# Two feed-forward blocks in one kernel: the fourth tile's transposes placed inside a gate product, high halves first in the next one, the first tile normalised on VectorE, the last tile stored in halves

### Which function is being tuned?

```python
def attn(x, w_gate, w_up, w_down):                     # block A
    s = silu(einsum('bsh,ih->bsi', x, w_gate))
    _, idx = top_k(-abs(s), I // 2)                    # the smaller half, per token
    s = s with s[idx] = 0
    s = s * einsum('bsh,ih->bsi', x, w_up)
    return einsum('bsi,hi->bsh', s, w_down)

def ffn(x, gate_Wq, ..., down_zero):                   # block B
    Wg, Wu, Wd = dequantize(...)                       # (nibble - zero) * scale, groups of 64
    g = einsum('bsh,ih->bsi', x, Wg)
    u = einsum('bsh,ih->bsi', x, Wu)
    return einsum('bsi,hi->bsh', silu(g) * u, Wd)

x = x + layernorm(attn(layernorm(x), ...))
x = x + layernorm(ffn(layernorm(x), ...))
```

### What does the change do?

In each batch the transposes of the fourth tile move from behind the fourth gate group into it, ahead of its block 3. The first group on the columns of tiles 2 and 3 waits for their high halves only; it runs its 16 products with the high half of x first, then waits for the low halves and runs the other 8. At the start, VectorE normalises tile 0 itself, the transposes of tile 1 move into the first product ahead of its block 4, and VectorE's order around them changes. At the end, the statistics of the last tile's first half are taken earlier, and its rows are normalised, added and stored in two halves of 512 columns.

```diff
@@ gpsimd
                 for t in range(BT):
                     rstd(norm(b, 2 * BT + t), t)
-                    pool.wait_ge(out_ready, b * BT + t + 1)
-                    pool.dma_start(out[b * BT + t], Y[:, t, :]).then_inc(out_stored[t], 16)
+                    if b * BT + t < NT - 1:
+                        pool.wait_ge(out_ready, b * BT + t + 1)
+                        pool.dma_start(out[b * BT + t], Y[:, t, :]).then_inc(out_stored[t], 16)
+            for n, cols in enumerate((slice(0, D // 2), slice(D // 2, D))):
+                pool.wait_ge(out_ready, NT + n)
+                pool.dma_start(out[NT - 1][:, cols], Y[:, BT - 1, cols]).then_inc(out_stored[BT - 1], 16)
...
@@ scalar
             chunk_magnitude(0)
-            x_norm(0)
             chunk_high(0, first_half)
             x_high(0)
@@ vector
             x_front(0)
-            x_scale(0)
+            dve.wait_ge(rstd_ready, 1)
+            then(nc.vector.tensor_scalar(rx[:, 0:1], rs[:, 0:1], XS, None, ALU.mult))
+            nc.vector.tensor_scalar(x_slot[0], x_slot[0], mv[:, 0, 0:1], rx[:, 0:1], ALU.subtract, ALU.mult)\
+                .then_inc(xs_ready, 1)
             chunk_scales(0)
             x_front(1)
+            chunk_low(0, 0)
             x_scale(1)
-            chunk_low(0, 0)
             x_low(0)
             chunk_low(0, 1)
...
+                def last_rows():
+
+                    t, y, h = BT - 1, Y[:, BT - 1, :], D // 2
+                    dve.wait_ge(bank_free[t], group(b, 18) + 1)
+                    nc.vector.bn_stats(st[:, t, 6:12], y[:, h:D]).then_inc(last_stats, 1)
+                    dve.wait_ge(last_stats, 2)
+                    then(nc.vector.bn_aggr(mv[:, t, :], st[:, t, :]))
+                    nc.vector.tensor_scalar(mv[:, t, 1:2], mv[:, t, 1:2], EPS, None, ALU.add).then_inc(var_ready, 1)
+                    dve.wait_ge(rstd_ready, norm(b, 2 * BT + t) + 1)
+                    dve.wait_ge(x1_full, 16 * (b * BT + t + 1))
+                    for cols in (slice(0, h), slice(h, D)):
+                        then(nc.vector.tensor_scalar(y[:, cols], y[:, cols], mv[:, t, 0:1], rs[:, t:t + 1],
+                                                     ALU.subtract, ALU.mult))
+                        nc.vector.tensor_tensor(y[:, cols], y[:, cols], x1_row[:, cols], ALU.add).then_inc(out_ready, 1)
...
+                    if b == NB - 1 and t == 1:
+                        dve.wait_ge(bank_free[BT - 1], group(b, 16) + 1)
+                        nc.vector.bn_stats(st[:, BT - 1, 0:6], Y[:, BT - 1, 0:D // 2]).then_inc(last_stats, 1)
...
@@ tensor
-            def products(bank, lhs, rhs, blocks, at, width, rows_last=P, before=None):
+            def products(bank, lhs, rhs, blocks, at, width, rows_last=P, before=None, low_last=None):
+
+                terms = [(kb, ((0, 0), (0, 1)) if low_last else ((0, 0), (0, 1), (1, 0))) for kb in range(blocks)]
+                if low_last:
+                    terms += [(kb, ((1, 0),)) for kb in range(blocks)]
                 n = 0
-                for kb in range(blocks):
+                for i, (kb, parts) in enumerate(terms):
                     if before:
                         before(kb)
+                    if i == blocks:
+                        low_last()
                     m = rows_last if kb >= blocks - 2 else P
-                    for hx, hw in ((0, 0), (0, 1), (1, 0)):
+                    for hx, hw in parts:
...
                 def first_split(kb):
+                    if kb == 4:
+                        x_transposed(1)
                     if kb % 4 == 0:
                         pe.wait_ge(split_lo, 1 + kb // 4)
...
             x_transposed(0)
             pe.wait_ge(scales_ready, 1)
-            x_transposed(1)
...
                 loaded(load_gu(b, 0))
-                for first in range(2):
-                    for t in (2 * first, 2 * first + 1):
-                        n = tp_x(b, t)
-                        pe.wait_ge(lo_done[n % 2], n // 2 + 1)
-                    for n in range(4):
-                        bank, g = gu_group(b, n)
-                        pe.wait_ge(bank_free[bank], g)
-                        last = gate_up(n, first * 2 * P, 2 * P)
-                        if first:
-                            last.then_inc(mm_done[bank], 1)
-                        if first == 0 and n % 2:
-                            x1_transposed(2 + n // 2)
+                for t in range(2):
+                    n = tp_x(b, t)
+                    pe.wait_ge(lo_done[n % 2], n // 2 + 1)
+                for n in range(4):
+                    def fourth_rows(kb):
+                        if kb == 3:
+                            x1_transposed(3)
+
+                    bank, g = gu_group(b, n)
+                    pe.wait_ge(bank_free[bank], g)
+                    gate_up(n, 0, 2 * P, fourth_rows if n == 3 else None)
+                    if n == 1:
+                        x1_transposed(2)
+                for n in range(4):
+                    def low_rows():
+                        for t in (2, 3):
+                            place = tp_x(b, t)
+                            pe.wait_ge(lo_done[place % 2], place // 2 + 1)
+
+                    if n == 0:
+                        for t in (2, 3):
+                            place = tp_x(b, t)
+                            pe.wait_ge(hi_done[place % 2], place // 2 + 1)
+                    bank, _ = gu_group(b, n)
+                    gate_up(n, 2 * P, 2 * P, None, low_rows if n == 0 else None).then_inc(mm_done[bank], 1)
```

More of the change, by code:

```diff
@@ L279, in build @@
         hb_hi, hb_lo = sem("hb_hi"), sem("hb_lo")
+        last_stats = sem("last_stats")
         out_ready, out_stored = sem("out_ready"), sems("out_stored", BT)
@@ L551, in _ @@
                     rstd(norm(b, 2 * BT + t), t)
-                    pool.wait_ge(out_ready, b * BT + t + 1)
-                    pool.dma_start(out[b * BT + t], Y[:, t, :]).then_inc(out_stored[t], 16)
+                    if b * BT + t < NT - 1:
[4 more added lines that the diff above has]
+                pool.dma_start(out[NT - 1][:, cols], Y[:, BT - 1, cols]).then_inc(out_stored[BT - 1], 16)
             for t in range(BT):
-                pool.wait_ge(out_stored[t], 16 * NB)
+                pool.wait_ge(out_stored[t], 16 * (NB + (t == BT - 1)))
         @block.scalar
@@ L585, in x_norm @@
                 u, x = t % BT, x_slot[t % 8]
-                act.wait_ge(norm_ready, t + 1)
+                act.wait_ge(norm_ready, t)
                 nc.scalar.activation(x, x, ACT.Identity, scale=rx[:, u:u + 1], bias=nb[:, u:u + 1]).then_inc(xs_ready, 1)
@@ L1181, in _ @@
                         start_pair(q + 2, t - 2)
-                out_rows(BT - 1)
+                    if b == NB - 1 and t == 1:
+                        dve.wait_ge(bank_free[BT - 1], group(b, 16) + 1)
+                        nc.vector.bn_stats(st[:, BT - 1, 0:6], Y[:, BT - 1, 0:D // 2]).then_inc(last_stats, 1)
+                if b < NB - 1:
+                    out_rows(BT - 1)
+                else:
+                    last_rows()
         @block.tensor
@@ L1299, in x1_transposed, with gate_up @@
                     transposes(tp_x(b, t), lambda k: rows[:, k, :], KB)
-                def gate_up(n, at, width):
+                def gate_up(n, at, width, before=None, low_last=None):
                     load = load_gu(b, n // 4)
@@ L1306, in gate_up @@
                     return products(bank, lambda hx, hw, kb, m: w[:, hw, kb, cols],
-                                    lambda hx, hw, kb, m: xT_b[:, hx, kb, at:at + width], KB, at, width)
+                                    lambda hx, hw, kb, m: xT_b[:, hx, kb, at:at + width], KB, at, width, before=before,
+                                    low_last=low_last)
                 for c, t in DOWN_A:
```

### What did one profiled run look like?

One profiled execution on the slowest core, in us unless ns is written; L12 is line 12 of the kernel. 1 busy time (PEld: TensorE's weight loads), 2 busy tenths in 40 slices (PEclk: granted clock), 3 DMA queues, 4 the chain that ended last, 5 costly groups with the idle time before them and its releaser, 6 DMA issues.

```text
span 2892.0 us, 45463 instructions
## 1 busy us (share of the span) xinstructions
PE 2821.8 (98%) x19848; PEld 1958.2 (68%) x19848; DVE 2020.6 (70%) x2767; ACT 1282.2 (44%) x1306; POOL 295.5 (10%) x297
## 2 busy tenths in 40 slices
PE   7999999998989999999999999999999999999998
PEld 5666666665656886446898544898744689854477
DVE  7588786988879586887987698888689794221102
ACT  6343443884774453456453545626355542011100
POOL 1000000335436200000000000000000000000000
PEclk9999999999999999999999999999999999999999
DMA  5667776555545525233343332343423234232222
GB/s 195 195 247 259 253 247 235 186 198 217 178 140 214 207 96 206 110 130 122 132 161 142 152 148 106 121 173 117 193 99 144 110 128 161 85 113 106 96 112 99
DMA packets 83111, 458.05 MB, mean 158 GB/s; under 512 B 6880, under 2 KB 29664, under 8 KB 57056
## 3 DMA queue, kind: packets, MB, share of 16 engines
q1 hardware_dynamic: 66016, 393.27, 37.4%
q0 software_dynamic: 16896, 61.87, 5.5%
HBM read 347.11 MB, written 108.00 MB: 157 GB/s over the span
## 4 chain that ended last, share of the span: by engine, by line
PE 84%; DVE 6%; DMA 5%; ACT 3%; issue 2%; POOL 0%; SPq 0%; ACTq 0%; POOLq 0%; DVEq 0%
PE psum L1202 82%; DMA wgu_dram<-weights 3%; PE psum L1192 2%; DVE search_rows L965 2%; ACT y_rows L623 1%; DVE rows L911 1%; DVE search_rows L1007 1%; DVE candidates L975 0%; DMA rows<-in_wd_a 0%; DVE weights L903 0%; POOL y_rows L536 0%; ACT y_rows L581 0%; DVE weights L842 0%; ACT rows L609 0%; DMA search_rows<-s_dram 0%
## 5 line engine op out<-in xcount | busy, mean ns | idle before, releaser
L1202 PE MATMUL psum<-weights,transposed 128*128 128x256 f16 (+2 forms) x14592 | 1839.7, 289 | 21.1 <-ACT y_rows L617 21.1
L1202 PEld LDWEIGHTS psum<-weights,transposed 128*128 128x128 f16 (+1 forms) x14592 | 1429.7, 98 | 418.2 <-ACT y_rows L617 26.2
L1202 PE MATMUL psum<-transposed,weights 128*128 128x512 f16 (+1 forms) x4608 | 917.9, 362 | 9.7 <-issue 9.7
L1202 PEld LDWEIGHTS psum<-transposed,weights 128*128 128x128 f16 x4608 | 452.3, 98 | 472.8 <-issue 10.3
L623 ACT ACTIVATE junk<-search_rows,candidates 128x2752 uint8<-128x2752 f32 x192 | 496.0, 2583 | 226.7 <-DVE candidates L975 189.3
L965 DVE TENSOR_SCALAR_CACHE_REDUCE junk<-search_rows,candidates 128x2752 uint8<-128x2752 f32 x186 | 572.3, 3077 | 4.3
L1116 DVE SCALAR_TENSOR_TENSOR y_rows<-psum,hb_scales,y_rows 128x512 f32<-128x512 f32 x88 | 66.0, 750 | 310.0 <-PE psum L1202 309.8
L617 ACT ACTIVATE y_rows<-psum,unscales 128x344 f32<-128x344 f32 x256 | 134.4, 540 | 275.9 <-PE psum L1202 271.3
L511 POOL TENSOR_TENSOR rstd<-mean_var,minus_half 128x1 f32<-128x1 f32 x64 | 35.5, 554 | 1839.3 <-DVE mean_var L814 1839.3
L536 POOL TENSOR_TENSOR y_rows<-y_rows,weights 128x344 f32<-128x344 f32 x128 | 185.2, 1459 | 262.9 <-ACT y_rows L617 237.3
L623 ACT ACTIVATE y_rows<-search_rows,candidates 128x2752 uint8<-128x2752 f32 x64 | 165.4, 2585 | 63.8 <-DVE candidates L975 53.2
(11 more groups left out here) (116 smaller groups left out, 1460.0 us busy)
## 6 DMA issues: line engine op xcount, KB each, us to landing
weights<-wgu_dram SPq DMA_DIRECT2D x44, 2048.0 KB, 7.8
weights<-wda_dram SPq DMA_DIRECT2D x16, 2816.0 KB, 11.0
weights<-wdb_dram SPq DMA_DIRECT2D x16, 2816.0 KB, 9.6
s_dram<-y_rows POOLq DMA_DIRECT2D x32, 688.0 KB, 8.8
search_rows<-s_dram SPq DMA_DIRECT2D x16, 1376.0 KB, 8.2
weights<-s_dram SPq DMA_DIRECT2D x32, 688.0 KB, 4.6
su_dram<-y_rows POOLq DMA_DIRECT2D x32, 688.0 KB, 8.9
rows<-su_dram SPq DMA_DIRECT2D x16, 1376.0 KB, 12.1
```

The costliest lines, as they stand in the source:

```text
L1202: last = nc.tensor.matmul(PS[:, 4 + bank, at:at + width], lhs(hx, hw, kb, m), rhs(hx, hw, kb, m), start=n == 0, stop=n == 3 * blocks - 1)
```

### What were the times without the change?

| what | value |
|---|---|
| time, median of 3 runs | 2897.62 us (2896.25 to 2899.68) |
| the profiled execution | 2893.73 us, span 2892.0 us |
| TensorE matmuls busy | 2821.8 us, 98% |
| VectorE busy | 2020.6 us, 70% |
| ScalarE busy | 1282.2 us, 44% |
| mean granted TensorE clock | 0.994 of full speed |
| chain of waits that ended last | TensorE 84%, VectorE 6%, DMA 5%, ScalarE 3% |

### What did the forecast say?

The prediction took TensorE to bound the kernel, busy 2821.8 of 2892.0 us. Its terms, 9.7 + 0.5 + 1.7 = 11.9 us, took 2897.6 to 2885.7 us, with a range of 2882.5 to 2890.0.

### What happened to the run time?

New time over old: 0.9958, so close to no change.

The change takes 2886.55 us (median of 6 runs, 2884.41 to 2889.45) where the kernel before, on the same chip, takes 2896.93 us (6 runs): 10.4 us less by the medians, whose quotient is 0.9964. The ratio estimated from all these runs is 0.9958, with a 95% interval of 0.9947 to 0.9968 (9.3 to 15.4 us less). The profiled execution has a span of 2887.7 us and a mean granted clock (the clock that TensorE was given, as a share of its full speed) of 0.992. From there to TensorE's last product it rounds to 1.00 in both.

What follows compares the result with a forecast made beforehand.

Steps and rivals of the forecast that it cites:

- the hole in the gate stage: Gate stage: one wait of up to 2.4 us in each of four batches, 9.7 us together, all on the path.
- The step that failed: Gate stage: TensorE bounds the kernel, so idle time taken from it comes off the end, counted as 9.7 us.
- The cover of the wait: Gate stage: 15 matmuls and 16 high-half products, 3.4 us of work, cover a 2.4 us chain.
- The strongest way to the other side: Gate stage: transposes wait for a tile with 0.7 us slack, delaying searches; about 2899 us, no chance of its own.
- The end: Kernel's end: statistics leave the tail, extra instructions give some back, and the last transfer is halved; 1.7 us less.
- The statistics that left: Kernel's end: the first half's statistics leave the tail, saving 0.69 us.
- the guessed 1.2: Kernel's end: of 6.5 us from the last transfer's issue to the end, halving its size removes 1.2 us.
- The start: Kernel's start: normalising on VectorE, some 0.81 us, replaces ScalarE's 1.24 us; with later VectorE work, 0.5 us less.

Runs made afterwards that it cites:

- The longest: The kernel before, with ScalarE copying the fourth tile's high half twice so that each batch's hole grows: 2904.64 us (10 runs), ratio 1.0021.

### Why the forecast of 11.9 us less came close, and where its terms missed

**The main cause is the hole in the gate stage.** TensorE stood still 2.42 us in each of the four batches, because the low half of the fourth tile, which the next product needed, was made by ScalarE and VectorE in turn behind the tile's transposes. With the transposes moved into the group of products before, and the products of the high halves taken first in the next one, it waits no more. With this part alone the kernel took 2884.14 us against 2899.75, 10.1 to 18.3 us less; with the start and the end changed but not this part it took 2900.28 us, no difference that could be measured.

**The forecast sized this term at 9.7 us, the idle time; it measured 13.7 us.** That is the difference of the traces from the first transposes of h, the input of block A's down product, to TensorE's last product: 1911.74 us before and 1898.08 after. The step that failed is that idle time was the whole price. 9.7 us of it are the four waits. Another 3.3 us come from the granted clock: behind the holes of two of the four batches it averaged some 0.6 and 0.84 of full speed in the first two stretches of 3 us, and there the same 1980 products took 320.38 us instead of 318.71. Without the hole every batch is at full speed there. A sign of it stood in the trace of before: the first 9 products behind the first hole took 1.56 us, and the same 9 take 1.15 us in the kernel after. The last 0.6 us, 0.16 in each batch, stay unexplained; they are gained only where TensorE does not wait at all: with a wait of 0.83 us left in each batch, the batches were longer by that wait and these 0.16 us.

That the sum came within 1.5 us of the 10.4 us between the medians is in part luck. The gate stage gave 4.0 us more than forecast, the end 0.9 us less and the start about 0.5 us less; and the medians show 4.0 us less than the gate stage and the end gained in the traces.

**That the clock follows the hole, and not chance, was tried by the length of the hole.** A hole of 0.8 us was followed by a full clock in four of four batches, one of 2.42 us by a lower clock in two of four (the same two in the two kernels that have it), and one of 3.48 us in four of four, also in the batch whose DMA engines were idle. Each kernel was traced in one execution. The longest made the four batches 6.34 us longer in the trace, of which the idle time itself is 4.2. There the clock fell inside the hole, 0.4 to 0.8 us ahead of the next product, and cost 1.3 to 1.4 us a batch; behind 2.42 us it fell 0.5 to 0.6 us after the next product had begun, and cost 1.67 us. The Trainium skill, TensorE: Matmul & The Clock Gate, Part 1, describes two states, 1.2 GHz when TensorE has been idle and 2.4 GHz when it is busy; the trace agrees, with 0.50 granted in the idle end of the kernel and 1.00 under products. What makes the clock fall behind the same 2.42 us in one batch and not in the next is not shown by these runs.

**The cover of the wait was sized rightly.** The forecast had 15 products behind the transposes and 16 of high halves ahead of the first low one, against a chain of 2.4 us, and the tile ready 0.7 us ahead of its transposes. In the trace it was ready 0.5 us ahead, and nothing waited. The difference is a slip of the forecast: it wrote 0.109 us a product from 5.40 us for 48, which would be 0.1125, as the 5.40 us include the end of the last product. Counted from the start of these 48 at 1108.98 us, at 0.109 us each, the 33 of them ahead of the moved transposes end at 1112.58, 0.54 us behind the tile at 1112.04. With the transposes moved but the order of the halves as before, 0.83 us were left in each batch; 2.42 us less 15 products of 0.109 us is 0.78, where 0.7 had been expected. The strongest way to the other side, a tile that is late inside an open group, did not come about.

**The end was over-sized: 1.7 us forecast, 0.76 measured** (11.78 to 11.02 us behind TensorE's last product). The statistics that left saved 0.6 us of the 0.69 forecast. But half tiles cost more than half, 0.55 us to normalise against 0.81 for a whole one and 0.69 to add against 1.23, and gave back 0.4 us instead of 0.2. And the last store landed 2.3 us behind its issue instead of 2.9 us, so that half the bytes took off 0.6 us and not the guessed 1.2. The Trainium skill, SBUF — State Buffer, The DMA setup-cost knee, says that each transfer carries a roughly fixed cost that does not shrink with its size; this agrees with the 2.3 us that half the size still took.

**The start gained nothing that shows, where 0.5 us was forecast.** The transposes of tile 0 do begin 0.66 us sooner, counted from the first statistics of the rows (3.56 against 4.22 us). From those statistics to the start of the unbroken products at 82 to 83 us, though, it is 74.28 and 74.91 us in the two kernels with the new start and 74.28 to 75.14 us in the four with the old one. The spread comes from the first products: with the old start the first 24 took 4.91 to 5.77 us, where 24 took 3.66 us later on, and the four totals differ by just these amounts. What sets their speed is not shown (the granted clock reads 1.00 there), and a gain of 0.5 us is lost in it. Two things in the trace also work against the change; how much each took is not shown. VectorE's split of the first weights now runs beside the second tile's reciprocal square root on GpSimd, which took 1.89 us instead of 0.55, and VectorE then waited 0.45 us for it. And the transposes of tile 1 now stand inside the first product, ScalarE's copy of them waits there, and its normalising of tile 2 stands behind that copy, so that TensorE waited 0.49 us for tile 2. The Trainium skill, SBUF — State Buffer, Who interferes with whom, says that VectorE and GpSimd share one pair of ports under an exclusive lock; the trace agrees in that the square root ended 0.4 us behind the split. No run took the one apart from the other.

**The median moved by 10.4 us, less than the 14.4 us that the two traces show from the first transposes of h on** (13.66 and 0.76). Where the rest went is not shown. The stretch ahead of them, in which memory stores and searches are on the path, ended at 968.5 to 974.7 us in the four traces with the old start and at 973.7 and 978.6 us in the two with the new one; one store of weights on the path took anything from 23.0 to 26.5 us in these six. Kernels with the same start differ there by 5 to 6 us, so the difference of 10 us between the traces of before and after cannot be put down to the change, though part of it may be. The timed runs give a bound: with the start and the end changed alone the kernel took between 1.7 us less and 3.2 us more, and the end gains 0.8 us of that, so by this estimate the new start costs 4 us at most. The interval of the timed runs for the whole change, 9.3 to 15.4 us, holds the 14.4.

### What carries over to other kernels?

When a product waits for a chain of small steps on other engines, move the start of the chain into the product before and put the terms that need the chain's last step at the end of the product behind it: here 15 and 16 products of 0.109 us covered a chain of 2.4 us. Price a hole of TensorE by its idle time and by the clock of the stretch behind it: two waits of 2.42 us had cost 4.1 us each. Where traces differ by several us in an early stretch, compare traces by stretches that begin at a common instruction; this separated effects of 0.1 us here, where whole times differed by 5 us and more.

### What did the runs show of the hardware?

An idle stretch of TensorE of only 2.42 us was followed by the lower clock in two of four batches, the same two in both kernels that have it, at 1.67 us each. After 0.8 us this came in none of four batches, and with 3.48 us in all four, at 1.3 to 1.4 us each: there the fall came while TensorE still stood idle, whereas with 2.42 us it came 0.5 to 0.6 us into the work behind. A VectorE instruction that normalises half as many columns took 0.55 us instead of 0.81. A reciprocal square root on GpSimd of one column took 1.89 us instead of 0.55 while VectorE split the weights, in both kernels that have the new start.
